# A recommendation model (DLRM) on one core: PSUM evictions with the order of their elements turned around

**Trace summary.** How to read it: one execution, slowest core, us unless ns; L and a number is a source line. 1 busy time by engine, 2 the same in 40 slices (tenths; PEclk the granted TensorE clock), 3 DMA queues, 4 the chain that set the end, 5 groups by cost and what they waited for, 6 DMA issues and landing times.

```text
span 569.4 us, 8684 instructions
## 1 busy us (share of the span) xinstructions
PE 523.2 (92%) x3192; PEld 443.2 (78%) x3192; DVE 265.7 (47%) x522; ACT 229.1 (40%) x504; POOL 402.6 (71%) x423
## 2 busy tenths in 40 slices
PE   1997789999999999999898999999898989989896
PEld 0785678888888889888787878788787869778785
DVE  3985764445353535344342535244343534344442
ACT  4464573524352535352432425343342425334241
POOL 6777777777777777777777777777777777777200
PEclk9998899999999999999998999999999999999999
DMA  7754743333333333333333333333333334333100
GB/s 175 221 154 87 187 94 52 54 54 51 56 50 52 54 51 53 52 52 53 52 55 51 51 53 53 54 53 51 53 53 52 52 53 52 53 52 55 24 1 1
DMA packets 16926, 36.67 MB, mean 64 GB/s; under 512 B 7792, under 2 KB 8048, under 8 KB 16912
## 3 DMA queue, kind: packets, MB, share of 16 engines
q0 software_dynamic: 13312, 27.29, 29.8%
q1 hardware_dynamic: 3504, 9.20, 5.5%
q10 hardware_dynamic: 96, 0.00, 0.0%
HBM read 36.46 MB, written 0.01 MB: 64 GB/s over the span
## 4 chain that ended last, share of the span: by engine, by line
PE 52%; POOL 27%; issue 10%; DMA 4%; DVE 3%; ACT 2%; SPq 1%; ACTq 0%; DVEq 0%
POOL ring L354 27%; PE banks L770 17%; PE banks L711 13%; PE banks L635 7%; PE banks L746 4%; PE turned L645 4%; PE banks L720 3%; DMA ring<-tables,rows 3%; PE banks L751 2%; PE banks L729 1%; DMA staged<-bot_w 1%; DVE h L563 1%; SPq L316 0%; DVE w_top L521 0%; ACT vecs L413 0%
## 5 line engine op out<-in xcount | busy, mean ns | idle before, releaser
L354 POOL DMA_INDIRECT ring<-tables,rows x416 | 401.5, 965 | 128.3 <-issue 123.4
L770 PE MATMUL banks<-w_top,z 128*128 128x512 f32 x768 | 196.7, 402 | 3.1 <-DVE w_top L521 1.6
L770 PEld LDWEIGHTS banks<-w_top,z 128*128 128x128 f32 x768 | 139.3, 189 | 33.4 <-ACT z L450 3.7
L711 PEld LDWEIGHTS banks<-vecs 128*123 128x123 f32 x1024 | 115.5, 191 | 5.1 <-issue 4.1
L711 PE MATMUL banks<-vecs 128*123 128x104 f32 x1024 | 117.3, 273 | 1.8 <-ACT vecs L413 1.3
L384 ACT ACTIVATE vecs<-turned 128x512 f32<-128x512 f32 (+1 forms) x56 | 56.5, 1010 | 114.1 <-PE turned L645 113.9
L588 DVE COPY dots<-banks 32x208 f32<-32x208 f32 (+1 forms) x128 | 67.6, 528 | 74.1 <-PE banks L711 72.9
L431 ACT ACTIVATE dots<-banks 32x208 f32<-32x208 f32 x128 | 67.9, 531 | 75.1 <-PE banks L711 74.3
L527 DVE COPY vecs<-turned 128x512 f32<-128x512 f32 (+1 forms) x56 | 56.0, 1001 | 53.6 <-PE turned L645 53.3
L645 PE MATMUL turned<-ident,ring 128*128 128x128 f32 x416 | 64.2, 276 | 16.7 <-DMA ring<-tables,rows 16.6
L645 PEld LDWEIGHTS turned<-ident,ring 128*128 128x128 f32 x416 | 49.4, 142 | 28.3 <-issue 12.4
(11 more groups left out here) (60 smaller groups left out, 357.3 us busy)
## 6 DMA issues: line engine op xcount, KB each, us to landing
ring<-tables,rows POOLq DMA_INDIRECT x416, 3.3
staged<-top_w SPq DMA_DIRECT2D x12, 512.0 KB, 4.2
staged<-dense SPq DMA_DIRECT2D x6, 128.0 KB, 4.8
staged<-bot_w SPq DMA_DIRECT2D x1, 512.0 KB, 6.6
b_rows<-top_b SPq DMA_DIRECT2D x1, 512.0 KB, 6.0
w_rows<-top_w SPq DMA_DIRECT2D x1, 512.0 KB, 6.9
staged<-bot_w SPq DMA_DIRECT2D x3, 64.0 KB, 2.2
rows<-indices SPq DMA_DIRECT2D x1, 182.0 KB, 2.6
```

Source lines behind the costliest of these rows:

```text
L354: nc.gpsimd.indirect_dma_start(out=ring[:, f, :], out_offset=None, in_=table_rows, in_offset=bass.IndirectOffsetOnAxis(ap=rows[:, k, f:f + ...
L711: last = nc.tensor.matmul(dot_banks[n][0:DOT_ROWS, g // 4, g % 4 * P:g % 4 * P + 4 * TABLES], group.rearrange("p q f -> p (q f)")[:, 0:DOT ...
L770: last = nc.tensor.matmul(C[:, c, :], z0[:, zs, k, :], w_top1[:, ws, k, outputs(c)], start=at == 0, stop=at == len(products) - 1)
```

**Old kernel.**

- time, median of 3 runs: 572.75 us (570.13 to 573.59)
- profiled execution: time, span: 571.18 us, 569.4 us
- TensorE matmul busy: 523.2 us (92%)
- GpSimd busy: 402.6 us (71%)
- VectorE busy: 265.7 us (47%)
- ScalarE busy: 229.1 us (40%)
- mean granted TensorE clock: 0.987
- chain that ended last, by engine: PE 52%, POOL 27%, issue 10%, DMA 4%, DVE 3%, ACT 2%

**Computes.**

```python
# BATCH 2048, 26 tables of 12500 rows x 128, all float32
x = relu(dense_x @ bot_w0.T + bot_b0)          # 13 -> 512
x = relu(x @ bot_w1.T + bot_b1)                # 512 -> 256
x = relu(x @ bot_w2.T + bot_b2)                # 256 -> 128
ly = vmap(lambda W, idx: W[idx])(emb_W, lS_i)  # 26 gathered rows per sample
T = concatenate([x[:, None, :], transpose(ly, (1, 0, 2))], axis=1)   # 27 features
Z = einsum('bid,bjd->bij', T, T)               # all dots between features
Zflat = Z[:, _LI, _LJ]                         # 351 pairs below the diagonal
R = concatenate([x, Zflat], axis=1)            # 479
z = relu(R @ top_w0.T + top_b0)                # 1024
z = relu(z @ top_w1.T + top_b1)                # 1024
p = sigmoid(z @ top_w2.T + top_b2)
```

**Patch.** Two evictions from PSUM copy the same elements to the same places in another order. `turned` holds, per partition, [feature][q][g]; `vecs` holds [g][q][feature]. Before, the eviction ran over f, q, g with g innermost: reads in sequence, writes 512 bytes apart. Now it runs over g, q, f with up to four features innermost: writes in runs of four, reads 512 bytes apart. For the dots, PSUM holds [g][j] with a pitch of 128 elements in g and `dots` holds [j][g] with a pitch of 32 in j. Before, j was innermost: reads in sequence, writes 128 bytes apart. Now g is innermost: writes in runs of eight, reads 512 bytes apart.

```diff
         def vecs_out(tile, u):
             first, count = UNITS[u]
-            groups = vecs[:, PITCH * tile.half:PITCH * tile.half + PITCH, :, 1 + first:1 + first + count]
-            return groups.rearrange("p g q f -> p f q g")
+            return vecs[:, PITCH * tile.half:PITCH * tile.half + PITCH, :, 1 + first:1 + first + count]
 
         def turned_in(n, u):
-            return turned[n % 2][:, 0:UNITS[u][1], :].rearrange("p f (q g) -> p f q g", q=4)
+            return turned[n % 2][:, 0:UNITS[u][1], :].rearrange("p f (q g) -> p g q f", q=4)
 
         def dots_in(src, q):
             groups = src[32 * q:32 * q + (32 if q < 3 else FEATURES), :, :].rearrange("i b (g c) -> i (b g) c", g=4)
-            return groups[:, :, q * TABLES:(q + 1) * TABLES]
+            return groups[:, :, q * TABLES:(q + 1) * TABLES].rearrange("i g j -> i j g")
 
         def dots_out(n, q):
-            return dots[32 * q:32 * q + (32 if q < 3 else FEATURES), :, 8 * n:8 * n + 8].rearrange("i j g -> i g j")
+            return dots[32 * q:32 * q + (32 if q < 3 else FEATURES), :, 8 * n:8 * n + 8]
```

**Outcome.** Change in run time: +0.36%.

The changed kernel takes 574.22 us (median of 20 runs, 571.67 to 576.83); the kernel before, in 20 runs, 572.0 us (570.03 to 574.34). The ratio is 1.0036, with a 95% interval of 1.002 to 1.0052: about 2 us slower. The profiled execution took 575.36 us with a span of 573.5 us, 4.1 us above the span of before.

What follows compares the result with a forecast made beforehand. The prediction took GpSimd's gathers and gaps (529.8 us) to pace the kernel, with the last tile on TensorE behind them. Only 0.25 us of that tile would go: 572.75 - 0.3, about 572.4 us, range 569.3 to 575.5.

Steps and rivals of the forecast that it cites:

- a gain of 0.3 us: Whole kernel: 572.75 - 0.3, about 572.4 us; what stays is the last tile's 0.25 us behind the dots' eviction.
- the stated range: Whole kernel: 569.3 to 575.5 us around 572.4 us, its width beyond the gain being the scatter between executions.
- GpSimd's gathers pace the kernel: Whole kernel: 416 gathers and the gaps before them, 401.5 + 128.3 = 529.8 us, set the pace; TensorE keeps pace.
- the change doesn't touch the gathers: GpSimd: the change removes no instruction, moves no data elsewhere and touches other engines, not the pacing GpSimd.
- 529.8 us of gathers and gaps: GpSimd: 401.5 us busy time of 416 gathers plus 128.3 us of gaps, nearly all its own issue time.
- The sizes of the evictions: ScalarE and VectorE: 531 ns to roughly 0.35 us and 1074 ns to 0.7 us, if stepped PSUM reads are free.
- The 0.25 us to be gained in the last tile: TensorE, last tile: shorter wait for the dots' eviction before their transposes, 0.25 us; other tiles wait longer for gathers instead.
- The way to slower that the prediction named: Both evictions doubled by stepped PSUM reads: TensorE loses 16 us in all, 588 us; slower by over 1% 0.08.

**Why the prediction was wrong.**

The prediction was 572.4 us, no change but for a gain of 0.3 us. The kernel took 574.22 us, inside the stated range, but the time went the other way: 0.36% slower (0.20% to 0.52%), about 2 us. That it lies inside is owed to the width given to the range for scatter, not to the mechanism.

**The main cause.** GpSimd issues 416 gathers, indirect DMAs that fetch table rows, one behind the other. Two of them in the first 50 us are held, each for 1.0 us (1.96 instead of 0.94 to 0.95 us), behind a weight split: a VectorE instruction that makes the low part of a piece of the top layers' weights once ScalarE has made the high part. ScalarE's eviction ahead of each split takes 0.74 to 0.75 us instead of 1.11 to 1.13, so the split starts sooner and now just ahead of the gather instead of just behind it.

The traces show it in all eight kernels. From the start of a gather at 34 to 35 us, which is held in every one, to the start of the ninth after it, it is 12.33 to 12.35 us in the four that evict these two units (2 and 4 of the first tile) in the old order, and 14.50 to 14.52 us in the four that evict them in the new: 2.2 us more. The times go along: the four with the new order there took 1.0016 to 1.0047 times the time of the kernel before, the three others 0.9991 to 1.0009. With only these two evictions in the new order the kernel took 573.42 us, 1.0047 times the time of before (1.0025 to 1.0069). With the whole change except these two it took 572.58 us, 1.0007 times (0.9985 to 1.0029). With the old order in all that is evicted in the first 80 us, and the new one in the rest, it took 571.3 us, 0.9991 times (0.9976 to 1.0007).

The loss stays because the gathers follow each other without a free slot to the end and the last tile waits for the last of them: in the profiled execution of the changed kernel they were 2.75 us late at 91 us and still 2.3 us late at the end. Of the 2.75 us, 0.57 us had arisen by 34 us, before these two evictions; the gathers of the first 25 us, which run ahead of any changed instruction, scatter by as much from kernel to kernel.

**That GpSimd's gathers pace the kernel** was right. In all eight profiled executions the span is the end of the last gather's issue plus 37.6 to 37.8 us, or plus 39.3 to 39.4 us where TensorE's clock falls in the last tile.

**That the change doesn't touch the gathers** is the step that failed. The prediction took 529.8 us of gathers and gaps as fixed, and asked only whether a faster eviction could shorten a wait on TensorE. It didn't ask what an earlier eviction sets going on the other engines. The runs showed in its place that the new order moves the end of the last gather's issue from 531.74 to 534.08 us, 2.3 us later, and that the stretch with the two held gathers by itself makes 2.2 us. The profile of before gave a hint: a mean of 965 ns per gather, while gathers in the loop take 945 ns. The difference, 416 times 20 ns or some 8 us, comes nearly all from 16 gathers of the first 82 us, which take up to 1.98 us; 14 of them began while a VectorE instruction with two SBUF inputs ran. The gathers could thus be lengthened by VectorE, and the start of its splits hung on ScalarE (a wait of 0.20 us stood ahead of the split). Whether a gather is held turns on which of the two starts first: the split began 0.22 us after the gather before the change and 0.08 us ahead of it after.

The Trainium skill, on the page "SBUF — State Buffer", section "Who interferes with whom", says that a VectorE instruction with two SBUF inputs contends with a GpSimd instruction that reads SBUF, and that the order of issue decides which of the two blocks. The trace agrees for the gather, whose row numbers lie in SBUF: it takes 1.96 us behind the split and 0.95 us ahead of it. It doesn't show the split blocked the other way round: the split takes 1.22 to 1.23 us in both cases. No run here takes apart which part of the gather is held. The same section infers that such an instruction leaves descriptor generation alone; the gathers held here go the other way, and the measurement decides.

**The sizes of the evictions** were right: forecast at about 0.35 and 0.7 us, they took 334 ns on ScalarE and 372 to 379 ns on VectorE for the dots, 731 ns on ScalarE and 717 ns on VectorE for the units. The loss is no price of stepped reads.

**The 0.25 us to be gained in the last tile**, where TensorE was to wait less for the dots' eviction ahead of their transposes, were not there. The row that showed that wait was one of the weight load; the matmul behind it came no sooner without it. The waits for gathered rows, to which the prediction gave this time back in the other tiles, didn't grow either: 15.0 us in 16 waits after, 16.6 us in 17 before. In the timeline of the kernel before, the last tile's dots and then their transposes:

```profile
534.96 7.03 PE L711 MATMUL banks<-vecs 128*123 128x104 f32 x64
...
543.23 1.61 PE L720 MATMUL banks<-ident,dots 128*128 128x128 f32 x13
```

In the kernel with the new order everywhere but in the first 80 us:

```profile
534.92 7.03 PE L714 MATMUL banks<-vecs 128*123 128x104 f32 x64
...
543.19 1.58 PE L723 MATMUL banks<-ident,dots 128*128 128x128 f32 x13
```

It is 8.27 us from the first dot to the first transpose in both, though the evictions in between were faster by a third.

**The way to slower that the prediction named**, doubled evictions from stepped reads of PSUM, didn't happen; the kernel became slower by another way, which it didn't name.

**What stays open** is how the 2 us divide. TensorE's clock fell in the last tile in the profiled executions of the changed kernel, of those with the dots' or the units' eviction alone in the new order, and of the change without the two evictions. It did not in that of the kernel before, of the two evictions alone, and of the one with the first 80 us as before. From the last gather's issue to the end of the span it is 39.3 to 39.4 us with the fall and 37.6 to 37.8 us without, so it costs about 1.7 us where it happens. The fall is not the change's alone: the clock fell once earlier in the kernel before too (0.66 from 305 to 310 us), and in four earlier tiles of the kernel with the first 80 us as before, where the gathers went on at their pace. Whether the last tile is one of those hit differs from kernel to kernel. With six more transposes ahead of each of TensorE's last waits for gathered rows, in the changed kernel, it was 37.6 us, and the kernel took 1.0016 times the time of before (0.9998 to 1.0034). How often the fall happens in either kernel wasn't measured, since each has one profile; the whole change without the two evictions, which showed the fall, leaves at most 0.29% for it.

Nor does a profiled execution show the 2.0 us as a whole at the end: the last issue ends between 531.4 and 534.4 us over all kernels, because other gathers of the first 80 us are held or not as well. It ends as late with the two evictions alone (532.87 us) as with all the others (532.96 us). And with all the units' evictions in the new order, which holds the same two gathers, the kernel took 1.0017 times the time of before (1.0000 to 1.0034), less than with the two by themselves (1.0025 to 1.0069): the times place their share no closer than these intervals do.

**What to carry to other kernels.**

An engine that is off the critical path sets when the next instructions start on its neighbours; ask what a faster instruction starts earlier, and whether that meets the pacing engine. Where the pacing engine's mean exceeds its usual duration, find the long ones in the timeline and what they started behind, before calling its time fixed. A wait of a weight load need not be a wait of the matmul: look at the distance between matmuls.

**What the runs showed of the hardware that was not expected.**

- A gather issued by GpSimd is held while a VectorE instruction with two SBUF inputs runs, if that started even 0.05 us earlier (34.61 and 34.66 us): 1.96 to 2.00 us instead of 0.95 us. The later it starts within the 1.22 us of the instruction, the less it loses: in the kernel before 1.81 us at 0.22 us behind the start, 1.56 at 0.48, 1.33 at 0.71 and 0.97 at 1.06. One that started 0.09 us ahead of the instruction is not held (45.83 against 45.92 us, 0.94 us). A VectorE instruction with one PSUM and one SBUF input doesn't hold it: in the kernel before, a gather at 43.94 us took 0.94 us beside one that began at 43.86 us.
- The order of the elements alone makes evictions from PSUM faster. On ScalarE, with writes in runs of four (16 bytes) and reads 512 bytes apart, 512 elements take 731 ns; with sequential reads and writes 512 bytes apart they take 1074 ns; with both in sequence, 598 ns. The Trainium skill's page "SBUF — State Buffer", section "Door 1: The DMA port swizzle", tells of lines of 16 bytes in SBUF within which accesses run at full rate; the gain agrees with that, and the 133 ns left over go with the stepped reads or with the rest of the access pattern, which no run here takes apart.
- TensorE's clock fell behind waits of 1.30 and 0.95 us for gathered rows, and did not behind 1.44 and 0.58 us, nor, with only two evictions changed, behind 1.19 and 0.96 us: the length of these waits alone doesn't decide it.
